# A two-layer interaction network: gathers, one sum and one halving placed elsewhere in the first blocks

## The diff under test

On GpSimd, the four gathers of step -2 are issued there (behind a wait for the first block's second low part) instead of with the four of step -1. The first sum of scaled quarters, of block 0 and d = 0, is issued at place 7 of step 0, ahead of the low part, instead of at place 12. On VectorE, the halving of step 1 stands at place 13 instead of 8.

```diff
@@ gpsimd step @@
-                        if has(i, inner, 0 if d >= 2 else -1):
+                        if has(i, inner, 0 if d >= 2 else -1) and not (not inner and (i, q) == (0, 12)):
                             sum_scaled(i if d >= 2 else i - 1, (d - 2) % DQ)
                         if has(i, inner, ahead):
                             fold_scaled(k, d % DQ)
+                    if not inner and (i, q) == (0, 7):
+                        sum_scaled(0, 0)
                     for g in range(2):
                         if q == POOL_AT["pair_low_2"][g]:
                             pair_low(i, inner, g)
@@
                     for n in range(4):
                         if POOL_AT["gather"][n] == q and fetch:
-                            if not inner and i == -2:
-                                continue
-                            if not inner and i == -1:
-                                gather(4 * group - 4 + n, parity)
+                            if not inner and i == -2 and n == 0:
+                                pool.wait_ge(pair_lo_ready[1], 1)
                             gather(4 * group + n, parity)
@@ vector step @@
-                    if q == DVE_AT["halve"][0]:
+                    if q == (13 if not inner and i == 1 else DVE_AT["halve"][0]):
                         halve_chains(i, inner, 0)
```

## The computation

```python
def _cin_forward(inputs, filters):          # inputs: 1024 x 32 x 32
    x0 = inputs
    prev = inputs
    outs = []
    for W in filters:                       # (1, 32*32, 128), (1, 32*128, 128)
        z = jnp.einsum('bhd,bmd->bhmd', x0, prev)
        b, h, m, d = z.shape
        z = z.reshape(b, h * m, d)
        cur = jnp.einsum('bpd,pn->bnd', z, W[0])
        cur = jax.nn.relu(cur)
        prev = cur
        outs.append(cur)
    result = jnp.concatenate(outs, axis=1)
    return jnp.sum(result, axis=-1)
...
h = jnp.concatenate([z, dense_ctx], axis=1)
h = jnp.maximum(h @ W_top1 + b_top1, 0.0)
h = jnp.maximum(h @ W_top2 + b_top2, 0.0)
y = h @ W_top3
```

## Baseline

| what | value |
|---|---|
| time, median of 3 | 1713.99 us (1712.83 to 1714.29) |
| profiled execution | 1714.45 us, span 1712.2 us |
| TensorE matmul busy | 1635.8 us (96%) |
| VectorE, ScalarE, GpSimd busy | 88%, 79%, 77% |
| TensorE matmul busy in 80 to 100 us, granted clock | 17.32 us, 0.91 |
| the same in 100 to 120 us | 13.49 us, 0.83 |
| the same in 120 to 140 us | 20.00 us, 1.00 |
| gather (L282), mean of 256 | 1070 ns, and some 0.30 us of issue between two |
| halving (L650), mean of 128 | 736 ns |

### One profiled run, no edit

How to read it: one execution, slowest core, us unless ns; L and a number is a source line. 1 busy time by engine, 2 the same in 40 slices (tenths; PEclk the granted TensorE clock), 3 DMA queues, 4 the chain that set the end, 5 groups by cost and what they waited for, 6 DMA issues and landing times.

```text
span 1712.2 us, 30025 instructions
## 1 busy us (share of the span) xinstructions
PE 1635.8 (96%) x7080; PEld 1329.3 (78%) x7080; DVE 1509.2 (88%) x4726; ACT 1356.3 (79%) x4470; POOL 1322.1 (77%) x1068
## 2 busy tenths in 40 slices
PE   0579999999999999999999999999999999999998
PEld 0468888888888888888888888888888888888863
DVE  0679999999999999999999999999999989988874
ACT  1458888888888888888888888888888888888850
POOL 7778888888888988888878888888888766666530
PEclk9989999999999999999999999999999999999999
DMA  3666776776677677766776776676777766676430
GB/s 107 168 134 156 159 157 147 159 166 147 149 162 165 130 162 162 162 136 156 163 157 142 159 166 145 151 162 135 160 160 163 162 134 157 155 158 130 91 70 0
DMA packets 131736, 248.53 MB, mean 145 GB/s; under 512 B 24193, under 2 KB 53121, under 8 KB 131490
## 3 DMA queue, kind: packets, MB, share of 16 engines
q0 software_dynamic: 45056, 138.44, 44.6%
q1 hardware_dynamic: 86034, 108.63, 20.4%
q10 hardware_dynamic: 528, 0.39, 0.1%
HBM read 100.57 MB, written 12.59 MB: 66 GB/s over the span
## 4 chain that ended last, share of the span: by engine, by line
PE 94%; POOL 3%; DVE 2%; issue 1%; DMA 0%; ACT 0%; ACTq 0%; DVEq 0%; POOLq 0%
PE bank L735 30%; PE bank L737 30%; PE bank L736 30%; POOL rows L282 2%; PE bank L755 1%; PE bank L821 1%; DVE chain L638 1%; PE bank L813 0%; DVE halves L650 0%; PE bank L811 0%; PE bank L812 0%; DVE pair_z L592 0%; POOL pair_lo L294 0%; DVE w_l L556 0%; PE bank L829 0%
## 5 line engine op out<-in xcount | busy, mean ns | idle before, releaser
L468 ACT ACTIVATE work<-bank,x_rows 128x128 f32<-128x128 f32 x4064 | 1148.8, 390 | 244.2 <-PE bank L737 230.4
L638 DVE SCALAR_TENSOR_TENSOR chain<-bank,x_rows,chain 128x128 f32<-128x128 f32 x3072 | 848.5, 344 | 68.1 <-PE bank L737 59.1
L735 PE MATMUL bank<-w_h,cur_h 128*128 128x512 f32 x2048 | 800.6, 391 | 14.2 <-DVE chain L638 8.3
L737 PE MATMUL bank<-w_l,cur_h 128*128 128x512 f32 x2048 | 798.2, 390 | 0.0
L736 PE MATMUL bank<-w_h,cur_l 128*128 128x512 f32 x2048 | 798.1, 390 | 0.0
L735 PEld LDWEIGHTS bank<-w_h,cur_h 128*128 128x128 f32 x2048 | 385.4, 188 | 102.5 <-DVE chain L638 11.0
L737 PEld LDWEIGHTS bank<-w_l,cur_h 128*128 128x128 f32 x2048 | 385.2, 188 | 80.3
L736 PEld LDWEIGHTS bank<-w_h,cur_l 128*128 128x128 f32 x2048 | 385.6, 188 | 79.5
L350 POOL TENSOR_TENSOR scaled_sum<-work 128x512 f32<-128x512 f32 x256 | 340.0, 1328 | 73.7 <-ACT work L468 69.2
L294 POOL TENSOR_TENSOR pair_lo<-pair_z,pair_hi 128x1024 fp32r<-128x1024 f32 x124 | 315.9, 2548 | 72.9 <-DVE chain L638 71.6
L638 DVE SCALAR_TENSOR_TENSOR chain<-bank,x_rows,scaled_sum 128x128 f32<-128x128 f32 x1024 | 287.4, 344 | 57.1 <-PE bank L737 50.1
(11 more groups left out here) (61 smaller groups left out, 610.4 us busy)
## 6 DMA issues: line engine op xcount, KB each, us to landing
work<-work POOLq DMA_DIRECT2D x256, 512.0 KB, 5.0
rot<-turned SPq DMA_DIRECT2D x256, 256.0 KB, 5.2
base<-turned SPq DMA_DIRECT2D x63, 256.0 KB, 4.7
last_hl<-turned SPq DMA_DIRECT2D x128, 64.0 KB, 4.4
turned<-columns SPq DMA_DIRECT2D x248, 32.0 KB
rows<-tbl,ids_now POOLq DMA_INDIRECT x256
turned<-columns SPq DMA_DIRECT2D x256, 16.0 KB
work<-w SPq DMA_DIRECT2D x1, 2048.0 KB, 11.4
```

Of the source, the lines that this page charges most:

```text
L468: mul = act.activation(scaled[:, d, g, N * j:N * j + N], bank[:, U_SCALED[q], N * j:N * j + N], ACT.Copy, scale=x_rows[:, r % 8, f, d:d + 1])
L638: dve.scalar_tensor_tensor(chain[:, d, j, :], bank[:, U_CHAINED[GROUPS * d + g], N * j:N * j + N], x_rows[:, slot % 8, GROUP * (GROUPS + g ...
L735: pe.matmul(acc, wh, hi, start=start, stop=False)
L737: return pe.matmul(acc, wh, lo, start=False, stop=stop)
```

## Expected

TensorE, busy for 96% of the span, was taken as the bound, with only early idle stretches to win. 2.2 + 6.5 + 3.0 - 2.0 = 9.7 us takes 1714.0 to 1704.3 us, range 1701.0 to 1710.5 us.

## Measured

The edit hardly moved the run time (-0.31%).

The changed kernel takes 1708.57 us (median of 10 runs, 1706.86 to 1709.86) against 1713.87 us (1712.61 to 1715.98): a ratio of 0.9969, 95% interval 0.996 to 0.9977, or 5.3 us less. The profiled execution took 1708.63 us with a span of 1706.4 us.

A forecast was written before the change was run, and what follows sets the result against it.

The forecast's parts named there:

- The first fold: On GpSimd: with four gathers moved earlier, the fold at 77.11 goes out near 72 us and has landed by 77.
- The first sum was forecast near 80.3: GpSimd's sum of scaled quarters, begun at 87.64, can run near 80.3, taking away TensorE's 2.16 us idle before 90.21.
- hardly moves: GpSimd's next sum stays near 92.4; TensorE has work until about 93.5, so it shouldn't stop there.
- The halving of step 1 was forecast near 108: VectorE's halving comes five groups of fields later, when the second low part is nearly over; TensorE's 6.50 us stop goes.
- That GpSimd's work holds a halving off: The 7.26 us halving, ending only after GpSimd's low part, was read as VectorE kept off SBUF while GpSimd worked.
- The bad case of the prediction: Halving meets low part and sum again, earlier gathers delay block 1's rows; both stops longer by some 4 us: 1718 us.
- comes back if TensorE doesn't stop: Half-clock matmuls after each of TensorE's two idle stretches lose about 1.5 us twice; 3.0 us is regained without the stops.
- 2.0 us for what that same halving might still wait: Deduction from the 6.50 us gain: the moved halving on VectorE perhaps still waits 2 us.
- terms for the two stops and their clock: TensorE's gains: 2.2 us from the first stop, 6.5 us from the second, 3.0 us from half clock behind both.

## Review

### Why the prediction was right in direction and off in size

**The main cause, outright.** The change took away two stops of TensorE, and a third one came up behind them: the next halving on VectorE was held for 4.25 us, instead of taking 0.68 us, until GpSimd's second low part of that step was over. Gone are the idle 2.16 us before 90.21 and the idle 6.50 us before 114.41, with about 1.5 us of half clock behind each: 11.7 us. New are 3.33 us of idle before 133.01 and again some 1.5 us of half clock (matmul steps of 0.43 us from 134.76 to 137.75). The difference, 6.9 us, is what the trace offers against a measured gain of 5.3 us (5.8 us between the two profiled spans). About 0.5 us of what is left doesn't come from the change: the first matmul started at 57.93 instead of 57.45, and among the profiled kernels with the same order up to there this start differs from 57.41 to 58.18.

**What held.** The first fold was forecast near 72 us and went out at 72.30. The first sum was forecast near 80.3 and began at 80.55; the second "hardly moves" from 92.4 and began at 92.34; TensorE had work until then and didn't stop. The halving of step 1 was forecast near 108 and began at 108.29. That GpSimd's work holds a halving off was right: the halvings at 108.29 and 127.67 both ended 0.55 to 0.57 us after GpSimd's low part. With that second halving placed one group of fields later, it began 0.70 us later and was 1.0 us shorter, with the same distance to the low part's end. The bad case of the prediction, in which the halving of step 1 meets a low part and a sum again and the earlier gathers hold up block 1, didn't come: that halving took 1.59 us.

The Trainium skill states the rule, in SBUF — State Buffer, section "Who interferes with whom": a VectorE instruction with two SBUF inputs contends with a GpSimd instruction that reads SBUF, and one of them fully blocks. The traces agree with it: the halving, which has two SBUF inputs, took 7.35 us across GpSimd's low part, sum and low part and 0.68 us where it met a break between them, and the chain operations, which have one of their inputs in PSUM, kept 0.27 us each across a low part. What the runs show is this timing; that the place is SBUF is the rule's part of the explanation. Transfers are not the cause: a halving took 0.68 us at a DMA share of 0.94.

**The step that failed.** The prediction took the stops to be over once step 1's halving came near the end of the low part ("comes back if TensorE doesn't stop"), and allowed 2.0 us for what that same halving might still wait. That wait cost TensorE nothing: the halving was 1.59 us long, and there was no stop. What cost 4.8 us was the next halving of that kind, one step on, which the sum has no term for. In the kernel before it had taken 0.68 us, and only because of the long stop: with TensorE held up for 6.5 us, GpSimd caught up, idled 4.32 us before 123.44, and was just at the end of its sum when the halving came (sum 137.18 to 138.48, halving 138.46). The timelines of GpSimd and VectorE in the kernel before:

```profile
123.44 1.30 POOL L350 TENSOR_TENSOR scaled_sum<-work 128x512 f32<-128x512 f32 x1 [4.32 <-ACT work L468]
...
137.18 1.30 POOL L350 TENSOR_TENSOR scaled_sum<-work 128x512 f32<-128x512 f32 x1
...
139.06 2.72 POOL L294 TENSOR_TENSOR pair_lo<-pair_z,pair_hi 128x1024 fp32r<-128x1024 f32 x1
```

```profile
138.46 0.68 DVE L650 TENSOR_TENSOR halves<-chain 128x512 f32<-128x512 f32 x1
```

Without that stop GpSimd works from 101.3 to 131.4 us with no gap over 0.31 us, and the halving comes inside its sum: 0.94 us after the sum's start, where it had been 1.28 us.

Three kernels show it. With only the halving of step 1 moved, the next one was held 4.26 us too, and the kernel took 1711.57 us. With only the GpSimd part, the long stop stayed (6.50 us), the next halving took 0.69 us, and the kernel took 1711.67 us. With the whole change and one 1.39 us gather of step 2 issued behind the low part instead of ahead of it, the sum ended at 126.93, the halving came at 127.20 and took 0.68 us, the stop was gone, and the kernel took 1703.29 us, a ratio of 0.9934 (0.9918 to 0.9951). Moving the halving of step 2 itself to place 13 gave 1704.69 us. So the forecast's terms for the two stops and their clock, 2.2 + 6.5 + 3.0 = 11.7 us, hold for a kernel in which the next halving isn't held: by the ratio, the kernel with the later gather gained 11.3 us. The 2.0 us taken off for the wait of step 1's halving stood for nothing that happened, and by luck it covered part of the term of 4.8 us that was missing.

**What each part is worth.** Alone, the VectorE part gives 2.1 us and the GpSimd part 2.0 us; together they give 5.3. The intervals (0.998 to 0.9999 and 0.9977 to 0.9996) are too wide to tell whether the parts simply add up. Counted from the first matmul to VectorE's first halving of step 3, the profiled executions gain 3.6, 2.8 and, together, 6.3 us. The GpSimd part alone leaves the longest stop and moves it 3.4 us forward. With the four gathers alone put back, the kernel took 1710.15 us; the intervals (0.9964 to 0.9984 against 0.996 to 0.9977) overlap, so their share, 1.4 us at that same halving and 1.9 us counted from the first matmul, is shown by the trace only.

**What stays open.** A halving that came 0.94 us after the start of the sum (127.67 against 126.73) was passed over in favour of the low part, although the sum's record ends 0.53 us ahead of the low part's start; the same happened after 0.94 and 0.95 us in two other kernels. One that came 0.90 us after the start of a sum with no low part behind it (116.48 against 115.58) went in right at the sum's end, and took 1.03 us. Those that came 1.25 to 1.56 us after the start, with a low part behind, went in at once. That the low part already stands in line while the sum ends would explain it, but no run here shows that. Open too is why the medians of the two parts alone lie 1.1 us (VectorE) and 1.7 us (GpSimd) above what was expected of them.

### What to carry to other kernels

A stall on one engine can be what keeps the others in step. When it is removed, look at the next place where the same two engines meet, and ask whether it was quick by itself or only because the stall let one of them catch up; the record of the kernel before can't show that, and its time there (0.68 us) isn't a price for the kernel after. Where VectorE must read two SBUF inputs beside a busy GpSimd, place that instruction where GpSimd's order has a break, or move GpSimd's descriptor work so that a break lies there: here, bringing GpSimd's sum 0.6 us forward against the halving (1.56 us between their starts instead of 0.94) was worth some 5 us.

### What the runs showed that was not expected

- A held halving waits for more than the GpSimd instruction it meets. With the GpSimd part alone, at 102.54 (and in the kernel before at 105.96), it met the first low part, and was held through that, the sum and the second low part, 7.35 us in all, though the records have a gap of 0.53 us between sum and second low part. The section of the Trainium skill cited above has the later one blocked until the first has finished; here it was blocked for longer, and the measurement decides.
- The price of a stop in clock isn't fixed. After stops of 6.50 us five matmuls stepped by 0.43 us in the kernel before and twelve in the one with the GpSimd part alone (its slowest run of ten). After its stop of 3.33 us the changed kernel ran at steps of 0.23 us for 1.7 us and only then at 0.43 us, for 3.0 us; after a stop of 3.4 us with the VectorE part alone, and after one of 1.3 us, the steps stayed at 0.23 us. The granted clock was 0.50 in 114 to 117 us of the kernel before, 1.2 of 2.4 GHz. The Trainium skill, in TensorE: Matmul & The Clock Gate, "Part 1: The HAM clock gate", says that the number of slow matmuls at the start of one kernel differs from run to run. The five and twelve steps here come after a stop and from two kernels, each profiled once, so no run here shows it.
